# A half-filled last tile moved to place 10 of 13, with two down products held back

### What is the reference?

```python
x = x + jnp.tanh(g_xattn[0]) * _L0_xattn_ref(_layernorm(x, axis=-1), ctx_2048, ...)
x = x + jnp.tanh(g_ffn[0]) * _L0_ffn_ref(_layernorm(x, axis=-1), w_gate, w_up, w_down, ln_weight)
...
def _L0_ffn_ref(x, w_gate, w_up, w_down, ln_weight):
    h = jax.nn.silu(bit_linear(x, w_gate)) * bit_linear(x, w_up)     # 512 -> 2048
    h = rms_norm(h, ln_weight)
    return bit_linear(h, w_down)                                    # 2048 -> 512
```

### Which lines change?

The folded half tile is taken at place 10 and the last two whole tiles come behind it, as 11 and 12. Their rows in memory shift with them (`first_row`). Down of the half tile and of tile 11 are issued behind gate and up of tile 12, each into a bank of its own; the last tile has its own turned y (`yq_last`) and output buffer (`ob2`). Of tile 12's y, ScalarE and GpSimd round the first half and VectorE the second, which is turned and multiplied first.

```diff
+HALF = 10
...
+        def down_bank(t):
+            return (bank[t - HALF + 1] if isinstance(t, int) and t > HALF else bank[1])[:, :]
...
+        def ffn_steps(eng, step, half_step):
 
             for t in range(3):
                 step(t, t % 2, t // 2)
-            pairs_loop(eng, 3, 6, step)
-            for t, rows in ((9, (P, P, P)), (10, (P, P, TAIL)), (11, (P, P, 0))):
+            pairs_loop(eng, 3, 4, step)
+            for t, rows in ((7, (P, P, P)), (8, (P, P, TAIL)), (9, (P, P, P))):
+                step(t, t % 2, t // 2, *rows)
+            half_step()
+            for t, rows in ((11, (P, P, 0)), (12, (P, 0, 0))):
                 step(t, t % 2, t // 2, *rows)
...
# sync queue
+            turn_xq(11)
+            store_out(9, 1)
             turn_y_halves()
-            store_out(NT - 1, 1)
-            store_out(NT, 0, TAIL)
+            turn_xq(12)
+            turn_y(11)
+            turn_y(12, (1, 0))
+            store_out(HALF, 0, TAIL)
+            store_out(11, 1)
+            store_out(12, 0)
...
# ScalarE
+            def half_step():
+                y_round(HALF - 1, 1, 0)
+                silu(HALF, 0, 0)
+                y_round(HALF - 1, 1, 1)
+                silu(HALF, 0, 1)
+                y_second(HALF - 1, 1)
+                o_high(HALF + 2)
+                square_halves(0)
+                square_halves(1)
+                xq_round(HALF + 1)
+                xq_whole(HALF + 1)
...
+            ffn_steps(act, ffn_step, half_step)
+            y_round(NT, 0, 0)
...
# VectorE
+            def round_last():
+
+                c = slice(F // 2, F)
+                dve.wait_ge(qs_ready, NT + 1)
+                nc.vector.tensor_scalar(z[0][:, c], z[0][:, c], f_qs[0], ROUND, ALU.mult, ALU.add).then_inc(last_rounded, 1)
+                dve.wait_ge(last_rounded, 1)
+                dve.wait_ge(y_turned[1], wholes(NT) * 16)
+                nc.vector.tensor_scalar(y_int[:, c], z[0][:, c], -ROUND, 1.0, ALU.add, ALU.mult).then_inc(y_whole[1], 1)
...
                 if ahead and not first:
                     residual(t + 1, 1 - par, (t + 1) // 2 if isinstance(t, int) else turn + par, ahead)
                     x1_stats(t + 1, 1 - par, ahead)
+                    if behind_half:
+                        halves_summed()
                     x1_mean_var(t + 1, ahead)
                     center(t + 1, 1 - par, ahead)
                 if not second:
                     by_up(t, 0, rows)
+                if behind_half:
+                    h_scales(HALF, 0)
+                    round_halves()
                 if ahead and not first:
                     xd_largest(t + 1, ahead)
...
                 h_scales(t, par, rows)
-                if not (isinstance(t, int) and t == 0):
+                if not (isinstance(t, int) and (t == 0 or t > HALF)):
                     second_sublayer(t - 1, 1 - par)
...
+            ffn_steps(dve, ffn_step, half_step)
+            round_last()
+            second_sublayer(HALF, 0, TAIL)
+            second_sublayer(HALF + 1, 1)
+            second_sublayer(NT, 0)
...
# TensorE
+            def half_step():
+                attention_out(HALF + 1)
+                gate_up_halves(0)
+                gate_up_halves(1)
+                down(HALF - 1)
...
+                if isinstance(t, int) and t == HALF + 1:
+                    swap_halves()
                 if behind and not second:
                     gate_up(t, par, (0, 1), rows)
                 gate_up(t, par, (2, 3), rows)
-                if behind:
-                    down(t - 1, 0)
-                    down(t - 1, 1)
+                if behind and not (isinstance(t, int) and t > HALF):
+                    down(t - 1)
...
-            ffn_steps(pe, ffn_step)
-            gate_up_halves(0)
-            gate_up_halves(1)
-            swap_halves()
-            down(NT - 1, 0)
-            down(NT - 1, 1)
+            ffn_steps(pe, ffn_step, half_step)
             down_halves()
+            down(HALF + 1)
+            down(NT, (1, 0))
```

More of the change, by code:

```diff
@@ L333, in qk_count, with blocks_before, halves, wholes @@
             return 96 * (b // SLOTS + 1)
-        def ffn_steps(eng, step):
+        def blocks_before(t):
+            return t * NJ - (2 if isinstance(t, int) and t > HALF else 0)
+        def halves(t):
+            return t * 2 - (2 if isinstance(t, int) and t > HALF else 0)
+        def wholes(t):
+            return t - (1 if isinstance(t, int) and t > HALF else 0)
+        def last(t):
+            return isinstance(t, int) and t == NT
+        def half(t):
+            return isinstance(t, int) and t == HALF
+        def first_row(t):
+            return t * P - (P - TAIL if isinstance(t, int) and t > HALF else 0)
+        def out_buffer(t, par):
+            return ob2 if last(t) else ob[par]
+        def dequantise(t, par):
+            return f_dq_half if half(t) else f_dq[par]
+        def y_turned_into(t):
+            return yq_last if last(t) else yq
+        def down_bank(t):
+            return (bank[t - HALF + 1] if isinstance(t, int) and t > HALF else bank[1])[:, :]
+        def ffn_steps(eng, step, half_step):
             for t in range(3):
                 step(t, t % 2, t // 2)
-            pairs_loop(eng, 3, 6, step)
-            for t, rows in ((9, (P, P, P)), (10, (P, P, TAIL)), (11, (P, P, 0))):
+            pairs_loop(eng, 3, 4, step)
[3 more added lines that the diff above has]
+            for t, rows in ((11, (P, P, 0)), (12, (P, 0, 0))):
                 step(t, t % 2, t // 2, *rows)
@@ L453, in store_out, with turn_y @@
                 sp.wait_ge(out_ready, t + 1)
-                sp.dma_start(out_rows[bass.ds(t * P, rows)], ob[par][0:rows, :]).then_inc(out_stored[par], 16)
-            def turn_y(t, rows=P):
-                if not (isinstance(t, int) and t == 0):
[L458 to L462, removed]
+                sp.dma_start(out_rows[bass.ds(first_row(t), rows)], out_buffer(t, par)[0:rows, :]).then_inc(out_stored[par], 16)
+            def turn_y(t, order=(0, 1)):
+                if not last(t) and t > 0:
+                    sp.wait_ge(down_done, wholes(t))
+                for n in order:
+                    sp.wait_ge(y_whole[n], wholes(t) + 1)
+                    sp.dma_start_transpose(y_turned_into(t)[:, 8 * n:8 * n + 8, :],
+                                           y_int[:, F // 2 * n:F // 2 * (n + 1)]).then_inc(y_turned[n], 16)
             def turn_xq(t, rows=P):
@@ L478, in _ @@
             turn_y(0)
-            for t in range(1, NT):
+            for t in range(1, HALF):
                 turn_xq(t + 1)
-                if t + 3 <= NT:
-                    load_xb(t + 3, (t + 3) % 2, P if t + 3 < NT else TAIL)
+                load_xb(t + 3, (t + 3) % 2, TAIL if t + 3 == HALF else P)
                 if t == 1:
@@ L569, in weigh @@
                 for j in blocks:
-                    if j == 0 and not (isinstance(t, int) and t < 2):
+                    if j == 0 and last(t):
+                        pool.wait_ge(halves_whole, 2)
+                    elif j == 0 and not (isinstance(t, int) and t < 2):
                         pool.wait_ge(y_whole[0], t - 1)
                         pool.wait_ge(y_whole[1], t - 1)
-                    pool.wait_ge(h_done, t * NJ + (j + 1))
+                    pool.wait_ge(h_done, blocks_before(t) + (j + 1))
                     c = slice(512 * j, 512 * j + 512)
@@ L594, in keep_x1, with y_first_half @@
                 pool.wait_ge(x1_ready, t + 1)
-                if not (isinstance(t, int) and t < 2):
+                if not (isinstance(t, int) and (t < 2 or t == NT)):
                     pool.wait_ge(out_stored[par], turn * 16)
                 passed()
-                nc.gpsimd.tensor_copy(ob[par][0:rows, :], x1[par][0:rows, :]).then_inc(x1_kept, 1)
+                nc.gpsimd.tensor_copy(out_buffer(t, par)[0:rows, :], x1[par][0:rows, :]).then_inc(x1_kept, 1)
+            def half_step():
+                y_first(HALF - 1, 1)
+                ln_rstd(HALF + 1)
+                o_low(HALF + 2)
+                keep_x1(HALF, 0, HALF // 2, TAIL)
+            def y_first_half():
+                pool.wait_ge(first_rounded, 1)
+                pool.wait_ge(y_turned[0], HALF * 16)
+                passed()
+                nc.gpsimd.tensor_scalar(y_int[:, 0:512], z[0][:, 0:512], -ROUND, 1.0, ALU.add, ALU.mult).then_inc(halves_whole, 1)
             def ffn_step(t, par, turn, rows=P, ahead=P, ahead2=P):
                 second = isinstance(t, int) and t == 1
+                behind_half = isinstance(t, int) and t == HALF + 1
                 if second:
                     weigh(t, par, (0,), rows)
-                if not (isinstance(t, int) and t == 0):
+                if behind_half:
+                    rms(HALF)
+                elif not (isinstance(t, int) and t == 0):
                     y_first(t - 1, 1 - par)
@@ L619, in _ @@
             pool.wait_ge(lnw_in, 16)
[L620 to L627, removed]
```

(89 more changed lines are left out.)

160 lines of the change are left out of this document (61 added, 99 removed).

### Where does the old version spend its time?

How to read it: one execution, slowest core, us unless ns; L and a number is a source line. 1 busy time by engine, 2 the same in 40 slices (tenths; PEclk the granted TensorE clock), 3 DMA queues, 4 the chain that set the end, 5 groups by cost and what they waited for, 6 DMA issues and landing times.

```text
span 524.6 us, 8312 instructions
## 1 busy us (share of the span) xinstructions
PE 469.4 (89%) x2854; PEld 302.2 (58%) x2854; DVE 365.9 (70%) x674; ACT 320.1 (61%) x560; POOL 229.5 (44%) x250
## 2 busy tenths in 40 slices
PE   0699979979989897989889999988999999999966
PEld 0699979979975444544445554434455555555522
DVE  4787634438766894868688895387777777777762
ACT  0366626745656564656656766667777777777760
POOL 1000000000137866666345473147777777777630
PEclk9999997999999998999889999999999999999988
DMA  7889797899947887878668841112533333333323
GB/s 189 197 270 407 267 352 262 239 302 296 288 113 179 214 182 185 196 191 194 136 141 182 158 155 59 44 31 46 135 82 91 90 90 90 90 91 91 68 53 71
DMA packets 62834, 85.51 MB, mean 163 GB/s; under 512 B 37362, under 2 KB 48834, under 8 KB 61006
## 3 DMA queue, kind: packets, MB, share of 16 engines
q1 hardware_dynamic: 57614, 59.87, 45.6%
q0 software_dynamic: 3456, 12.58, 8.7%
q10 hardware_dynamic: 1728, 12.58, 7.0%
HBM read 57.94 MB, written 9.85 MB: 129 GB/s over the span
## 4 chain that ended last, share of the span: by engine, by line
PE 55%; DVE 13%; ACT 12%; DMA 11%; issue 6%; SPq 2%; POOL 0%; ACTq 0%; POOLq 0%; DVEq 0%
PE wide L1459 8%; PE bank L1286 7%; PE bank L1381 6%; PE bank L1327 6%; PE bank L1369 6%; PE wide L1355 6%; PE wide L1286 6%; PE bank L1384 5%; DMA ct<-ctx_t 5%; DMA qs<-nm_t 4%; PE bank L1469 4%; ACT p_t L724 3%; DMA wq_f<-wq 2%; ACT act L836 2%; ACT sq_junk L846 2%
## 5 line engine op out<-in xcount | busy, mean ns | idle before, releaser
L1020 DVE TENSOR_REDUCE row_max<-wide 100x2 f32<-100x722 f32 x128 | 110.2, 903 | 31.9 <-PE wide L1355 31.0
L724 ACT ACTIVATE p_t<-bank 121x400 f32<-121x400 f32 x192 | 91.4, 506 | 61.2 <-PE bank L1369 58.2
L1459 PE MATMUL wide<-w_q,xq 128*128 128x512 bf16 x384 | 86.9, 380 | 2.7 <-DVE h L1137 2.4
L575 POOL TENSOR_TENSOR z<-h,lnw 128x512 f32<-128x512 f32 x48 | 61.1, 1274 | 15.1 <-DVE h L1137 14.6
L1459 PEld LDWEIGHTS wide<-w_q,xq 128*128 128x128 bf16 x384 | 35.5, 98 | 51.6 <-DVE h L1137 8.0
L1369 PE MATMUL bank<-qs,ks 103*121 103x400 f32 x144 | 53.0, 398 | 13.4 <-DMA qs<-nm_t 6.8
L529 POOL DMA_DIRECT2D quant_in<-w_ffn x24 | 14.3, 595 | 100.3 <-PE bank L1327 93.8
L1327 PE MATMUL bank<-wv_f,ct 128*121 128x128 f32 x384 | 47.3, 282 | 5.5 <-DMA ct<-ctx_t 5.5
L1369 PEld LDWEIGHTS bank<-qs,ks 103*121 103x121 f32 x144 | 25.8, 187 | 45.4 <-ACT p_t L724 16.0
L1327 PEld LDWEIGHTS bank<-wv_f,ct 128*121 128x121 f32 x384 | 46.4, 193 | 6.1 <-DMA ct<-ctx_t 6.1
L967 DVE TENSOR_TENSOR ctl<-ct,cth 128x1445 fp32r<-128x1445 f32 x16 | 26.6, 1665 | 31.5 <-ACT cth L634 31.5
(11 more groups left out here) (160 smaller groups left out, 914.7 us busy)
## 6 DMA issues: line engine op xcount, KB each, us to landing
quant_in<-w_ffn POOLq DMA_DIRECT2D x24, 512.0 KB, 7.2
ct<-ctx_t SPq DMA_DIRECT2D x16, 722.0 KB, 9.9
abs_b<-w_ffn ACTq DMA_DIRECT2D x7, 1024.0 KB, 8.5
ks<-k_all SPq DMA_DIRECT2D x36, 181.0 KB
q_scratch<-qhl SPq DMA_DIRECT2D x16, 400.0 KB, 7.9
abs_a<-w_ffn ACTq DMA_DIRECT2D x5, 1024.0 KB, 7.5
qs<-q_scratch SPq DMA_DIRECT2D x12, 400.0 KB
xb<-x SPq DMA_DIRECT2D x12, 256.0 KB, 2.8
```

Of the source, the lines that this page charges most:

```text
L575: nc.gpsimd.tensor_tensor(z[par][0:rows, c], h[0:rows, c], lnw[0:rows, c], ALU.mult).then_inc(z_done, 1)
L724: nc.scalar.activation(p_t[:, j, :], bank[j % 2][0:KT, 0:HQ], ACT.Exp).then_inc(exp_done, 1)
L1020: nc.vector.tensor_reduce(row_max[b % 2][:, 2 * u:2 * u + 2], wide[u % 2][0:SQ, :, 0:SK], AX_X, ALU.max).then_inc(s_maxed, 1)
L1459: mm = nc.tensor.matmul(wide[j % 2][0:rows, m, :], xq[par][:, c, 0:rows], w_q[:, m * C + c, 512 * j:512 * j + 512], start=(c == 0), stop=( ...
```

### How long did it take before?

| what | value |
|---|---|
| median of 3 runs | 524.0 us (520.0 to 524.4) |
| the profiled execution's own time | 526.42 us |
| its span in the profile | 524.6 us |
| TensorE matmul busy | 469.4 us (89%) |
| VectorE / ScalarE / GpSimd busy | 365.9 / 320.1 / 229.5 us |
| TensorE matmul busy, 488 to 504 us | 16.00 of 16 us |
| TensorE matmul busy, 504 to 525 us | 10.54 of 21 us, granted clock 0.71, then 0.89 |

### What was predicted before the run?

The last tiles' chain through all engines, not TensorE alone, was taken to set the end: last scales at 516.5, then rounding about 2, turn 3.1, down 3.6, residual and store 3.5, about 529.5 of span; forecast 529.0 us, range 523.0 to 534.0.

### Faster or slower?

The edit cost 1.2% of the run time.

The changed kernel takes 530.84 us (median of 26 runs, 525.6 to 542.19) against 526.89 us for the kernel before (26 runs, 519.06 to 531.67), 4.0 us more. The ratio is 1.0118, 95% interval [1.0085, 1.015]: slower by about 6 us.

The account below looks back on a forecast made before the run.

Parts of the forecast that it names:

- main reason: Last tiles: each tile's own chain sets the end; held-back downs filling the last turn don't shorten it; slower by over 1%, chance 0.50.
- Place 10: Half tile's gate and up take 3.64 us, too short to hide tile 9's y turn; tile 11's start stays as today.
- Tile 11: Scales no sooner than today's 503.6; VectorE's joining, scaling and rounding of the half tile add 1 to 2 us.
- its sum: Last tile's scales at 516.5, then rounding, turn, down, residual and store: about 529.5 us of span, 529 of time.
- The last tile: Its silu waits behind tile 11's rounding; 12 us from tile 11's scales to its own, at 516.5.
- The end: After the last scales: rounding about 2 us, turn 3.1, down 3.6 with a little waiting, residual and store 3.5.

### Why was the prediction right, and where a step missed?

The prediction was 529.0 us, slower, in a range of 523 to 534; 530.84 was measured, 1.0118 times the kernel before. Against the 524.0 us that it started from it had forecast 5.0 us more; the runs show 4.0 (medians) to about 6 (ratio). Its direction and its main reason held.

**The main cause.** The end is set by a chain that runs through every engine once a tile: scales, rounding, silu and multiplies of the next tile, that tile's scales. Before, the last link was the folded half tile, 9.0 us from tile 11's scales to its own. Now it is a whole tile: 11.7 us where unused matmuls in TensorE's two long waits, ahead of the last tile's gate and up and ahead of its down, held the clock up, and 13.3 and 12.2 us in two profiles of the changed kernel itself. And tile 11's scales come no earlier for the half tile that went ahead: 27.9 and 28.5 us behind the first rounding of tile 9, against 25.9. These two alone, with the clock held up, make the stretch from that rounding to the end 4.8 us longer than before (52.0 against 47.2). The rest, 2 to 4 us in the two profiles, goes with the lower clock behind TensorE's waits, which grew from 6.4 to 11.9 us. In all the stretch grew by 8.7 us in the first profile (1.9 to tile 11's scales, 4.3 from there to the last ones, 2.4 behind them, each rounded) and by 7.0 in the second, where the times of many runs say 4 to 6.

What shows that it is this chain: three edits together (the attention output of tile 12 moved into the wait for y of tile 9, the half tile rounded later with its turn behind that of tile 12's input, the two long waits filled with unused matmuls) brought the ratio from 1.0118 [1.0085, 1.015] to 1.0029 [0.9979, 1.0079] and the stretch from 55.9 to 48.5 us. That is close to the 47.2 us of the kernel before and not under it, though the wait at place 10 was down to 1.7 us, the one ahead of tile 12's gate and up was filled, and the last products had their clock; the step between the last two scales was still 11.7 us. With the last tile's first two silu also put ahead of the rounding of tile 11, and GpSimd's part of that rounding behind two multiplies of tile 12, this step fell to 10.4 us, the stretch by 1.2 us and the ratio to 0.9971 [0.9931, 1.0012].

**Place 10: right.** The prediction said that the half tile's gate and up, 3.6 us instead of a whole tile's, no longer cover the turn of tile 9's y, and that tile 11's gate and up start where they do now. TensorE waited 3.0 us for that y, and the start is 13.37 us behind the rounding of tile 9 where it was 13.21.

**Tile 11: right in kind, the term too small.** The prediction allowed 1 to 2 us for VectorE's joining, scaling and rounding of the half tile, and its sum left 0.9 for it (516.5 - 12 - 503.6). Tile 11's scales came 1.9 us later than before, and 2.5 in the second profile. With the rounding of the half tile moved behind VectorE's fourth multiply, and its turn behind that of tile 12's input, they came at 26.4, 1.5 us earlier than in the first profile. Moving the attention output of tile 12 ahead, so that VectorE prepares tile 12 sooner, gave 1.7 (26.2). These are single profiles, and the two of the changed kernel differ by 0.6.

**The last tile: the mechanism missed, the size was short.** The prediction had its silu wait behind tile 11's rounding, and 12 us from scales to scales. In the changed kernel TensorE came later still: the last gate and up began 4.0 us late and ran at the lower clock, 9.57 us instead of 7.3, and the last tile's first silu waited 0.69 us for them while ScalarE, with the first half of tile 11's rounding done, stood free:

```profile
504.58 0.69 ACT L892 ACTIVATE act<-wide,small 128x512 f32<-128x512 f32 x1 [0.69 <-PE wide L1558]
```

Of the 4.0 us, 1.24 are the order on the sync queue, where the turn of tile 12's input stood behind the turn of the half tile's y, which waited for GpSimd. With that order changed and VectorE's rounding of the half tile moved back, the last gate and up began 2.9 us earlier, still 2.7 us after TensorE was free. The wait behind the rounding shows where the first two blocks of the last gate and up run at the full clock: with the waits filled, VectorE sat 1.88 us for that silu and the step took 11.7 us, close to the 12 predicted; with the half tile rounded later it sat 1.88 us too.

**The end: one term too small.** From the last scales to the end the prediction had about 13 us with 3.6 for the last down. It took 14.7 and 13.5, because down ran at the lower clock behind a wait of 3.1 us (6.47 and 5.31 us). The other terms held: a turn of 3.18 us, VectorE's half whole 1.5 us after its rounding began (515.94 to 517.42). A lower clock behind a wait was left out of the sum, although the profile before had one near its end, a granted clock of 0.71 from 504 to 512 us. The Trainium skill, "TensorE: Matmul & The Clock Gate", "Part 1: The HAM clock gate (the "warmup" mystery)", says that TensorE is gated to half its clock by default and that activity releases it; the granted clock of 0.50 from 500 to 505 us and from 520 to 525, behind the two long waits of the changed kernel, agrees.

**Luck in the total.** For the stretch the prediction had 52.1 us (529.5 - 477.4), and the two profiles show 55.9 and 54.2. The total came closer, because the part ahead of that stretch was shorter in these executions, 474.5 and 474.1 against 477.4; it varied from 472.2 to 477.5 over all profiles. And the sum's 529.5 us of span were put down as 529 us of time, though the profiled execution before took 1.8 us longer than its span (526.42 against 524.6).

**What stays open.** How much of the loss in a usual execution is the clock. Filling the waits took 2 to 4 us from the stretch (52.0 against 54.2 and 55.9); but the ratio with the waits filled, 1.0135 [1.0077, 1.0194], shows no gain. The other two edits by themselves, the attention output moved ahead (1.0091) and the half tile rounded later (1.0113), can't be told apart from the changed kernel by their times either; only all three together can, with or without the earlier silu. The kernel before was profiled once, so how far its 47.2 us vary isn't known.

### What carries over to other kernels?

Before a short piece of work is moved up from the end, see what it covers there and what its successor's own chain costs: a long piece as the last link lengthens the tail by the difference of the two chains (here 11.7 against 9.0 us), whatever the busiest engine saves. Held-back work fills the busy engine's wait and shortens nothing if the wait ends by a chain through other engines. Where a shorter piece takes a place in a pipeline, look for the transfers that the longer one hid, and for the queues whose order put one tile's transfer behind another's.

### What did the hardware show that was not expected?

TensorE's clock doesn't fall behind every wait of the same length. Ahead of the last down TensorE waited 3.0 to 3.1 us in four profiles: the product then took 6.47 and 5.31 us in the changed kernel, and 3.63 us, the full clock, in the runs with the attention output ahead and with the half tile rounded later. Inside the last gate and up, behind a wait of 2.10 us, 16 matmuls took 5.31 us with the half tile rounded later, and 3.63 us behind 2.11 us with all three edits. The Trainium skill, "TensorE: Matmul & The Clock Gate", "Part 1: The HAM clock gate (the "warmup" mystery)", says of a kernel's start that the number of slow matmuls varies from run to run of the same kernel. The two profiles of the changed kernel vary in the same way behind their waits (6.47 and 5.31 us, 9.57 and 8.44 us).

VectorE's rounding of 512 columns of the half tile took 0.49 us in the kernel before with GpSimd idle, and 1.16 us in the changed kernel beside a GpSimd multiply of 1.27 us that had started 0.4 us earlier:

```profile
491.76 1.27 POOL L618 TENSOR_TENSOR z<-h,lnw 128x512 f32<-128x512 f32 x1
...
492.16 1.16 DVE L1280 TENSOR_SCALAR z<-z,small 128x512 f32<-128x512 f32 x1
```

The Trainium skill, "SBUF — State Buffer", "Who interferes with whom", says that a VectorE instruction in one of its two-port modes, which a tensor_scalar like this can enter, shares a pair of ports with GpSimd, and that whichever issues first holds the pair for its whole instruction, the other blocked. The trace fits: VectorE's ended at 493.32, 0.29 us after GpSimd's. With the attention output of tile 12 ahead, the same rounding started 0.7 us behind the GpSimd multiply, took 0.87 us and ended 0.28 us after it.
